# One of layer 1's four-byte chunks as three passes over split operands, with the chunks in other slots

### Which function is being tuned?

```python
e = jnp.stack([tbl_0[ids[:, 0]], ..., tbl_31[ids[:, 31]]], axis=1)   # 1024 x 32 x 32
def _cin_forward(inputs, filters):
    x0 = prev = inputs
    outs = []
    for W in filters:                      # filter_0: 32*32 x 128, filter_1: 32*128 x 128
        z = jnp.einsum('bhd,bmd->bhmd', x0, prev)
        b, h, m, d = z.shape
        z = z.reshape(b, h * m, d)
        cur = jax.nn.relu(jnp.einsum('bpd,pn->bnd', z, W[0]))
        prev = cur
        outs.append(cur)
    return jnp.sum(jnp.concatenate(outs, axis=1), axis=-1)
...
h = jnp.maximum(h @ W_top1 + b_top1, 0.0)
h = jnp.maximum(h @ W_top2 + b_top2, 0.0)
y = h @ W_top3
```

### Which lines change?

Chunk 1 of layer 1 is no longer multiplied as a four-byte matmul. ScalarE copies its product into a high part (`z_hi`), VectorE subtracts to get the low part (`z_lo`), and TensorE makes three passes: high by high, high by low, low by high. The weights are split once at the start. GpSimd makes this chunk's product first (`MADE`). The splits stand at slot 13 (ScalarE) and slot 17 (VectorE) of the period two before the group's own; chunks 0, 1 and 2 move from slots 14, 21 and 28 to slots 20, 27 and 29. Groups 0 and 1 keep the four-byte form, so 62 groups change.

```diff
+SPLIT_CHUNK = 1
+MADE = [1, 0, 2, 3]
...
         elif n == 2:
-            places, far, relu = [-9, -6, -3, 2, 4], (-8, -5), (6, 7, 9)
+            places, far, relu, split = [-9, -5, -3, 2, 4], (-8, -5), (6, 7, 9), (-19, -15)
         else:
-            places, far, relu = [-18, -11, -4, 2, 4], (-8, -5), (6, 7, 9)
+            places, far, relu, split = [-12, -5, -3, 2, 4], (-8, -5), (6, 7, 9), (-19, -15)
...
+        if split:
+            z_hi[start + split[0]], z_lo[start + split[1]] = n, n
...
+        def made(g, i):
+
+            return (g - 2) * FULL + MADE.index(i) + 1
...
-                        product(g + 2, c)
+                        product(g + 2, MADE[c])
...
+            def high(g):
+                act.wait_ge(z_ready, made(g, SPLIT_CHUNK))
+                if g > 2:
+                    act.wait_ge(chunk_done, (g - 1) * CHUNKS + SPLIT_CHUNK + 1)
+                act.activation(z_hi[:, :], chunk(g % 2, SPLIT_CHUNK), ACT.Copy).then_inc(z_hi_ready, 1)
...
+            act.activation(w0_hi[:, :], w0_sum[:, ORDER[SPLIT_CHUNK], :], ACT.Copy).then_inc(w0_hi_ready, 1)
...
+            def low(g):
+                dve.wait_ge(z_hi_ready, g - 1)
+                dve.tensor_tensor(z_lo[:, :], chunk(g % 2, SPLIT_CHUNK), z_hi[:, :].bitcast(F32), ALU.subtract)\
+                    .then_inc(z_lo_ready, 1)
...
+            dve.tensor_tensor(w0_lo[:, :], w0_sum[:, ORDER[SPLIT_CHUNK], :], w0_hi[:, :].bitcast(F32), ALU.subtract)\
+                .then_inc(w0_lo_ready, 1)
...
-                    if g > 1:
-                        pe.wait_ge(z_ready, (g - 2) * FULL + i + 1)
+                    if g > 1 and k == SPLIT_CHUNK:
+                        pe.wait_ge(z_lo_ready, g - 1)
+                        pe.matmul(c_ps[:, :], w0_hi[:, :], z_hi[:, :], start=False, stop=False)
+                        pe.matmul(c_ps[:, :], w0_hi[:, :], z_lo[:, :], start=False, stop=False)
+                        last = pe.matmul(c_ps[:, :], w0_lo[:, :], z_hi[:, :], start=False, stop=False)
                     else:
-                        pe.wait_ge(first_z, g * FULL + i + 1)
-                    last = pe.matmul(c_ps[:, :], w0_sum[:, ORDER[k], :], chunk(g % 2, k),
-                                     start=(k == 0), stop=(k == CHUNKS - 1))
+                        if g > 1:
+                            pe.wait_ge(z_ready, made(g, i))
+                        else:
+                            pe.wait_ge(first_z, g * FULL + i + 1)
+                        last = pe.matmul(c_ps[:, :], w0_sum[:, ORDER[k], :], chunk(g % 2, k),
+                                         start=(k == 0), stop=(k == CHUNKS - 1))
```

More of the change, by code:

```diff
@@ L64, in layer1_slots @@
 def layer1_slots():
-    chunks, far_hi, far_lo, p_hi, p_lo, sum1 = {}, {}, {}, {}, {}, {}
+    chunks, far_hi, far_lo, p_hi, p_lo, sum1, z_hi, z_lo = {}, {}, {}, {}, {}, {}, {}, {}
     for n in range(1, GROUPS):
@@ L69, in layer1_slots @@
         if n == 1:
-            places, far, relu = [4, 6, 8, 10, 11], (6, 8), (13, 13, 14)
+            places, far, relu, split = [4, 6, 8, 10, 11], (6, 8), (13, 13, 14), []
         elif n == 2:
-            places, far, relu = [-9, -6, -3, 2, 4], (-8, -5), (6, 7, 9)
+            places, far, relu, split = [-9, -5, -3, 2, 4], (-8, -5), (6, 7, 9), (-19, -15)
         else:
-            places, far, relu = [-18, -11, -4, 2, 4], (-8, -5), (6, 7, 9)
+            places, far, relu, split = [-12, -5, -3, 2, 4], (-8, -5), (6, 7, 9), (-19, -15)
         chunks.update((start + s, (n, k)) for k, s in enumerate(places))
@@ L77, in layer1_slots @@
             table[start + s] = n
-    return chunks, far_hi, far_lo, p_hi, p_lo, sum1
-CHUNKS_AT, FAR_HI_AT, FAR_LO_AT, P_HI_AT, P_LO_AT, SUM1_AT = layer1_slots()
+        if split:
+            z_hi[start + split[0]], z_lo[start + split[1]] = n, n
+    return chunks, far_hi, far_lo, p_hi, p_lo, sum1, z_hi, z_lo
+CHUNKS_AT, FAR_HI_AT, FAR_LO_AT, P_HI_AT, P_LO_AT, SUM1_AT, Z_HI_AT, Z_LO_AT = layer1_slots()
 XE_SLOT, T_SLOT, XT_SLOT = 13, 16, 18
@@ L127, in dlrm_tower @@
         z = sb("z", [P, 2, FULL, COLS])
+        z_hi = sb("z_hi", [P, COLS], F32R)
+        z_lo = sb("z_lo", [P, COLS], F32R)
+        w0_hi = sb("w0_hi", [P, N1], F32R)
+        w0_lo = sb("w0_lo", [P, N1], F32R)
         z_far = sb("z_far", [P, 2, COLS])
@@ L212, in dlrm_tower @@
         z_ready = sem("z_ready")
+        z_hi_ready = sem("z_hi_ready")
+        z_lo_ready = sem("z_lo_ready")
+        w0_hi_ready = sem("w0_hi_ready")
+        w0_lo_ready = sem("w0_lo_ready")
         z_far_ready = sem("z_far_ready")
@@ L354, in product @@
                 par, k = g % 2, SPLIT[i]
-                if i == 0:
+                if i == MADE[0]:
                     pool.wait_ge(x_here_in[par], landed(g))
@@ L461, in period @@
                         relu_high(P_HI_AT[at])
+                    if at in Z_HI_AT:
+                        high(Z_HI_AT[at])
                     if at in FAR_HI_AT:
@@ L617, in period @@
                     at, block, slot = g * SLOTS + s, g * STEPS + s // BANKS, s % BANKS
+                    if at in Z_LO_AT:
+                        low(Z_LO_AT[at])
                     if at in FAR_LO_AT:
@@ L649, in _ @@
             dve.tensor_tensor(w0_sum[:, :, :], w0_sb[:, 0, :, :], w0_sb[:, 1, :, :], ALU.add).then_inc(w0_summed, 1)
+            dve.wait_ge(w0_hi_ready, 1)
+            dve.tensor_tensor(w0_lo[:, :], w0_sum[:, ORDER[SPLIT_CHUNK], :], w0_hi[:, :].bitcast(F32), ALU.subtract)\
+                .then_inc(w0_lo_ready, 1)
             dve.wait_ge(w0_far_hi_ready, 1)
@@ L840, in _ @@
             pe.wait_ge(w0_summed, 1)
+            pe.wait_ge(w0_lo_ready, 1)
             pe.wait_ge(w0_far_ready, 1)
```

### What did one profiled run look like?

The page is one execution under the profiler, slowest core; times in us unless marked ns, Lnnn a source line. Parts: engine busy times, 40 slices in busy tenths (PEclk is TensorE's granted clock), DMA queues, the critical chain, the costliest instruction groups (busy, mean ns, idle before and its releaser), DMA issues.

```text
span 1738.9 us, 27145 instructions
## 1 busy us (share of the span) xinstructions
PE 1686.3 (97%) x6935; PEld 1290.5 (74%) x6935; DVE 1483.3 (85%) x3968; ACT 1476.0 (85%) x5360; POOL 1386.6 (80%) x1149
## 2 busy tenths in 40 slices
PE   0899999999999999999999999999999999999999
PEld 0677777777777777777777777777777777777776
DVE  2688898898898888888889889888888888888895
ACT  2788888888888888888888898888888888888894
POOL 7788888888888888888888888888888886667650
PEclk9999999999999999999999999999999999999999
DMA  4312122212212212212212221221221221221100
GB/s 109 111 56 82 54 72 82 64 61 82 75 50 82 82 46 79 82 46 79 82 56 68 83 67 57 82 79 45 82 82 45 79 82 46 74 79 57 62 1 1
DMA packets 86806, 117.58 MB, mean 68 GB/s; under 512 B 14660, under 2 KB 36932, under 8 KB 86648
## 3 DMA queue, kind: packets, MB, share of 16 engines
q1 hardware_dynamic: 78456, 111.62, 19.7%
q0 software_dynamic: 8192, 4.21, 1.3%
HBM read 107.52 MB, written 8.26 MB: 67 GB/s over the span
## 4 chain that ended last, share of the span: by engine, by line
PE 92%; DVE 3%; POOL 2%; issue 2%; ACT 1%; DMA 0%; DVEq 0%; ACTq 0%
PE g_ps L754 26%; PE g_ps L755 26%; PE g_ps L753 26%; PE c_ps L738 12%; POOL emb L331 2%; DVE run L566 2%; DVE run L574 1%; PE c_ps L731 1%; ACT scaled L437 1%; PE xt_ps L723 0%; ACT g_ps L446 0%; PE g_ps L838 0%; PE g_ps L792 0%; PE g_ps L794 0%; PE g_ps L793 0%
## 5 line engine op out<-in xcount | busy, mean ns | idle before, releaser
L437 ACT ACTIVATE scaled<-g_ps,emb 128x128 f32<-128x128 f32 x3072 | 889.7, 418 | 39.9 <-PE g_ps L755 38.9
L753 PE MATMUL g_ps<-w_hi,p_hi 128*128 128x512 f32 x2048 | 907.1, 443 | 3.7 <-DVE run L574 2.1
L755 PE MATMUL g_ps<-w_hi,p_lo 128*128 128x512 f32 x2048 | 802.2, 392 | 0.0
L754 PE MATMUL g_ps<-w_lo,p_hi 128*128 128x512 f32 x2048 | 801.5, 391 | 0.0
L446 ACT ACTIVATE g_ps<-g_ps,emb 128x128 f32<-128x128 f32 x2048 | 590.8, 385 | 160.3 <-PE g_ps L755 160.2
L566 DVE SCALAR_TENSOR_TENSOR run<-g_ps,emb,run 128x128 f32<-128x128 f32 x2048 | 575.8, 343 | 57.2 <-PE g_ps L755 22.3
L345 POOL TENSOR_TENSOR scaled<-scaled 128x512 f32<-128x512 f32 x256 | 332.4, 1299 | 224.3 <-ACT scaled L437 208.4
L753 PEld LDWEIGHTS g_ps<-w_hi,p_hi 128*128 128x128 f32 x2048 | 384.7, 188 | 147.5 <-issue 58.7
L754 PEld LDWEIGHTS g_ps<-w_lo,p_hi 128*128 128x128 f32 x2048 | 384.9, 188 | 132.8 <-issue 60.6
L574 DVE TENSOR_TENSOR run<-g_ps,run 128x512 f32<-128x512 f32 x512 | 352.5, 688 | 138.7 <-ACT g_ps L446 118.6
L755 PEld LDWEIGHTS g_ps<-w_hi,p_lo 128*128 128x128 f32 x2048 | 384.3, 188 | 83.1
(11 more groups left out here) (110 smaller groups left out, 419.9 us busy)
## 6 DMA issues: line engine op xcount, KB each, us to landing
z<-x_rows SPq DMA_DIRECT2D x252, 256.0 KB, 4.2
x_here<-x_rows SPq DMA_DIRECT2D x63, 256.0 KB, 2.9
z_far<-x_rows SPq DMA_DIRECT2D x63, 256.0 KB, 4.7
x_rows<-xt SPq DMA_DIRECT2D x126, 64.0 KB
emb<-tbl,ids_sb POOLq DMA_INDIRECT x256, 2.9
z<-W_top SPq DMA_DIRECT2D x2, 512.0 KB
z<-w_a SPq DMA_DIRECT2D x1, 384.0 KB, 4.1
z<-w_b SPq DMA_DIRECT2D x1, 384.0 KB, 4.7
```

Of the source, the lines that this page charges most:

```text
L437: last = act.activation(scaled[:, step % SCALED_BUFS, (at * HPB + j) * N2:(at * HPB + j + 1) * N2], ring(step, slot)[:, j * N2:(j + 1) * N ...
L753: pe.matmul(to, hi, w_hi, start=True, stop=False)
L754: pe.matmul(to, hi, w_lo, start=False, stop=False)
L755: pe.matmul(to, lo, w_hi, start=False, stop=True).then_inc(ready, 1)
```

### How long did it take before?

| | before |
|---|---|
| time, median of 3 | 1741.61 us |
| time of the profiled execution | 1740.68 us |
| its span | 1738.9 us |
| TensorE busy | 1686.3 us (97%) |
| VectorE busy | 1483.3 us (85%) |
| ScalarE busy | 1476.0 us (85%) |
| GpSimd busy | 1386.6 us (80%) |
| chain that ended last | TensorE 92%, VectorE 3%, GpSimd 2%, issue 2%, ScalarE 1% |

### Did it help?

Slower: a run takes 0.98% more time than it did.

The changed kernel took 1758.59 us (median of 4 runs, 1758.49 to 1758.92) against 1741.72 us for the kernel before: a ratio of 1.0098, with a 95% interval of 1.0085 to 1.0112. It is 16.9 us slower.

The account below looks back on a forecast made before the run. TensorE was taken to bound the kernel where the change acts. A saving of 10.5 us less 3 and 2.5 us of waits left 5 us, so 1736 us was predicted, between 1730 and 1743.

Parts of the forecast that it names:

- What TensorE saves: On TensorE, three 0.23 us passes replace one 0.86 us chunk: about 0.17 us saved per group, 10.5 us in all.
- I expect them to be absorbed: ScalarE's copy (679 ns) and VectorE's subtraction (about 0.69 us) fall before VectorE idle places of 0.31 and 1.00 us, costing nothing.
- What the moved chunk costs: TensorE reaches banks sooner after chunk 0's move: 0.05 us wait per group, 3 us, plus 2.5 us for seven reduction periods.
- The other side: VectorE's burst and subtraction hold banks back, TensorE waits 0.3 us every period, losing 18.6 us: about 1749 us; slower, chance 0.14.

### Why was the prediction wrong?

The time was forecast at 1736 us, between 1730 and 1743, and came to 1758.59 us.

**What TensorE saves: right in kind and nearly in size.** The forecast was 0.17 us a group, 10.5 us, from a chunk of 0.86 us against three passes of 0.23 us. A period, in which one group is worked, is measured from one pass of the far chunk to the next. A quiet period, one without once-a-tile work in the way, lasted 25.74 us before, and 25.55 us with the three passes but no subtraction: 0.19 us.

**That VectorE's added subtraction would be absorbed: this step ("I expect them to be absorbed") failed, and what it left out is the main cause of the loss.** VectorE's subtraction with two SBUF inputs is held up by GpSimd, and VectorE then holds banks back from TensorE. The forecast priced the subtraction at 0.69 us from a VectorE instruction of the same size that reads PSUM, and set it against VectorE's idle places of 0.31 and 1.00 us. But the subtraction reads both inputs from SBUF, as GpSimd's instructions do, and GpSimd is busy four fifths of the time. It took 1219 ns in the mean, and 45 of 46 ended 0.54 to 0.56 us after the GpSimd instruction that they met. The kernel before already had a row of this kind: the addition into layer 2's sum, 128x512 with two SBUF inputs, took 977 ns in the mean.

With one input taken from PSUM instead, at the same size and the same place in the period, the subtraction took 680 ns and the kernel 1742.5 us, 1.5 us above the kernel before where the change itself is 16.9 us above: the two SBUF inputs cost 15.4 us. With the subtraction left out, the kernel took 1741.84 us. Added by itself to the kernel before, the subtraction cost 11.4 us. In that run six of the eight periods of a tile kept their length: there VectorE's idle time did absorb it, stretched as it was. The other two grew, by 0.3 and 1.1 us. The longer one follows a subtraction for the far chunk of 2.35 us, an instruction that takes 0.69 us in the kernel before and at most 1.46 us with one input in PSUM or with no subtraction. So part of the loss comes by way of that instruction; how large a part is open.

That GpSimd is what holds VectorE up is read from the coinciding ends and from the run with PSUM; no run took GpSimd's work away. What of the loss comes from VectorE's longer instructions and what from the GpSimd instruction that it holds up in turn (1.75 us instead of 1.29) is open too; the chain puts 21% of the span on VectorE and 2% on GpSimd, as much on GpSimd as before.

**What the moved chunk costs: seen, but mis-sized.** The forecast had 0.05 us of wait in every group, 3 us, and 2.5 us for seven periods with a reduction. Most periods had no such wait: with the slots moved alone six of eight periods stayed within 0.03 us of 25.74 in the tile from 533 us on. But two periods of each tile grew: by about 0.6 us where VectorE's reduction stands, where 0.4 us was forecast, and by about 0.5 us where the transpose now waits for ScalarE's copy of the embedding rows, which the forecast didn't have. That is 1.1 us a tile, and the run with the moves alone was 7.1 us slower. With the three passes the second of these periods grew to 26.5 us; ScalarE's copy of the chunk stands just ahead of the rows' copy there, in slot 13 of 32, and the transpose's weight load waits 1.19 us for it instead of 0.68. So the saving and the waits cancel: 1741.84 us without the subtraction. With chunk 0 back in its slot, the products in their old order and nothing split, the kernel took 1738.08 us.

**The other side.** The way to a slower end was named as 0.3 us of wait in every period, 1749 us: VectorE's burst and the extra subtraction holding banks back. The direction and the engine were right, at a chance of 0.14; its size was short, about 8 us of loss where 16.9 were measured. Its 0.3 us came from no row, and not every period waits: the periods of the changed kernel range from 25.5 to 27.0 us.

Step by step through the runs, each against its own kernel before, the change is +7.1 us for the moves, -6.3 us for three passes with ScalarE's copy (1748.11 to 1741.84), +0.7 us for the subtraction at 0.68 us (within the noise), +15.4 us for its two SBUF inputs: 16.9 us. The steps are differences of one run and the next, so they must add up; each holds only for this order.

### What carries over to other kernels?

Price a VectorE instruction by a row with the same kinds of operands: one with two SBUF inputs beside a busy GpSimd is not the one with an input in PSUM, however equal the shapes, and a mean hides it when the one at hand happened to miss GpSimd's arithmetic. The far subtraction, with two SBUF inputs, took 690 ns before; 43 of the 46 read ran beside the gather, the indirect DMA that GpSimd issues. Before idle time of VectorE is counted as free, look at what GpSimd does there. And when work moves away from a place on the bounding engine, look for the rare periods too, where another engine has its once-a-tile work: the slack of the common period doesn't tell of them.

### What did the runs show of the hardware?

The same 128x512 subtraction took 678 to 1581 ns in one kernel, by what GpSimd was doing. The far subtraction, half the partitions, took 2.36 us where it met two things of GpSimd in a row (the kernel after):

```profile
739.19 0.99 POOL L348 DMA_INDIRECT emb<-tbl,ids_sb  x1
740.19 1.30 POOL L356 TENSOR_TENSOR scaled<-scaled 128x512 f32<-128x512 f32 x1
```

```profile
739.69 2.36 DVE L566 TENSOR_TENSOR z_far<-z_far 64x512 fp32r<-64x512 f32 x1
```

It began 0.50 us before the addition and still ended 0.56 us after it, at 742.05 against 741.49 us, the same distance as behind a single instruction. So the recorded start doesn't tell which of the two goes first; GpSimd's spans are rough, and no run separates the part of the gather. Where the far subtraction began only 0.05 us into a gather (661.67 us), it took 0.69 us. An instruction with one SBUF input was stretched as well where each tile starts its sum: `sum<-run`, a TENSOR_SCALAR of 128x512, took 704 ns in the mean before and 1315 ns after.
